# First layer by halves and second layer's first scores by pieces of the keys in a two-layer transformer kernel

**Trace summary.** One profiled execution on the slowest core, in us unless ns is written; L12 is line 12 of the kernel. 1 busy time (PEld: TensorE's weight loads), 2 busy tenths in 40 slices (PEclk: granted clock), 3 DMA queues, 4 the chain that ended last, 5 costly groups with the idle time before them and its releaser, 6 DMA issues.

```text
span 194.4 us, 3959 instructions; the slowest of 8 cores (188.0 to 194.4 us)
## 1 busy us (share of the span) xinstructions
PE 169.5 (87%) x1245; PEld 126.8 (65%) x1245; DVE 117.7 (61%) x347; ACT 93.9 (48%) x212; POOL 54.4 (28%) x92
## 2 busy tenths in 40 slices
PE   7419995998199999999978999599999999999993
PEld 3114663975157786775666789488598678679751
DVE  5872929690468997736462198289489569620031
ACT  3001560463014585797074436255597379379520
POOL 8970000368455212320109103900030000000011
PEclk9856999699879999999996999789999999999997
DMA  5940043289940000000135119400000000000000
GB/s 128 263 155 0 0 94 73 57 136 282 337 165 3 0 5 0 3 0 3 29 99 175 48 19 162 126 0 3 2 3 0 3 0 2 30 0 0 3 0 27
DMA packets 7699, 11.85 MB, mean 61 GB/s; under 512 B 1384, under 2 KB 5112, under 8 KB 7424
## 3 DMA queue, kind: packets, MB, share of 16 engines
q1 hardware_dynamic: 7536, 11.47, 22.7%
q10 hardware_dynamic: 144, 0.13, 0.2%
HBM read 9.20 MB, written 0.29 MB: 49 GB/s over the span
## 4 chain that ended last, share of the span: by engine, by line
PE 57%; SPq 16%; DMA 12%; DVE 8%; issue 3%; ACT 1%; POOL 1%; DVEq 0%; ACTq 0%; POOLq 0%
PE bank L730 11%; SPq L625 11%; PE bank L748 10%; PE bank L714 10%; SPq L636 5%; PE bank L807 5%; DMA x_mid<-in_places 5%; PE bank L798 4%; PE bank L790 3%; PE bank L669 3%; DVE xn L997 3%; DMA expert_rows<-ohT 3%; DMA k_heads<-k_rows 2%; PE warm_ps L661 2%; PE bank L757 2%
## 5 line engine op out<-in xcount | busy, mean ns | idle before, releaser
L874 ACT ACTIVATE probs<-bank 128x512 f32<-128x512 f32 (+1 forms) x112 | 55.8, 571 | 36.5 <-PE bank L730 28.0
L714 PE MATMUL bank<-k_heads,q_rows 128*128 128x512 f32 (+3 forms) x128 | 47.9, 437 | 5.0 <-issue 2.6
L1073 DVE TENSOR_REDUCE row_max<-bank 128x1 f32<-128x512 f32 x64 | 40.1, 683 | 13.2 <-PE bank L714 13.0
L730 PE MATMUL bank<-q_maxed,k_heads 128*128 128x256 f32 x224 | 42.5, 306 | 4.8 <-DVE xn L1088 4.8
L730 PEld LDWEIGHTS bank<-q_maxed,k_heads 128*128 128x128 f32 x224 | 35.3, 196 | 9.4 <-issue 6.9
L1070 DVE CUSTOM_DVE_ANT_0 bank<-bank,in_second_s 128x256 f32<-128x256 f32 (+2 forms) x64 | 29.6, 519 | 7.9 <-PE bank L714 7.9
L714 PEld LDWEIGHTS bank<-k_heads,q_rows 128*128 128x128 f32 x128 | 23.4, 201 | 10.5 <-issue 8.2
L748 PE MATMUL bank<-probs,v_ext 128*32 128x256 f32 (+1 forms) x448 | 25.3, 367 | 0.3 <-ACT probs L874 0.2
L1150 POOL CAST max_part<-row_max 128x8 fp32r<-128x8 f32 x16 | 3.2, 200 | 79.1 <-DVE row_max L1073 46.2
L1167 POOL TENSOR_TENSOR spread<-xnT,spread 128x256 f32<-128x256 f32 (+1 forms) x24 | 21.3, 913 | 11.2 <-DMA spread<-expert_rows 11.2
L798 PE MATMUL bank<-spread,in_w_s 128*128 128x256 f32 x64 | 19.2, 402 | 2.0 <-issue 2.0
(11 more groups left out here) (119 smaller groups left out, 185.1 us busy)
## 6 DMA issues: line engine op xcount, KB each, us to landing
spread<-expert_rows SPq DMA_DIRECT2D x8, 256.0 KB, 7.6
in_w_s<-in_w SPq DMA_DIRECT2D x2, 1024.0 KB, 13.9
spread<-expert_rows SPq DMA_DIRECT2D x16, 128.0 KB, 6.3
k_heads<-k_rows SPq DMA_DIRECT2D x16, 64.0 KB, 2.0
k_heads<-k_rows SPq DMA_DIRECT2D x32, 32.0 KB, 2.7
in_second_s<-in_second SPq DMA_DIRECT2D x1, 645.5 KB, 9.4
in_rope_s<-in_rope SPq DMA_DIRECT2D x1, 512.0 KB, 7.5
in_expert_s<-in_expert SPq DMA_DIRECT2D x1, 512.0 KB, 10.2
```

Of the source, the lines that this page charges most:

```text
L714: mm = pe.matmul(bank[:, c:c + n], q_rows[:, g, P * qb:P * qb + P], k_heads[:, g, m, 0:n], start=True, stop=True)
L730: mm = pe.matmul(bank[:, c:c + queries(t, q0)], k_heads[:, g, m, P * kb:P * kb + P], q_maxed[:, g, q0:HCOLS * (t + 1)], start=True, stop=True)
L874: nc.scalar.activation(probs_of(l, g, t)[:, i, m, 0:n], W.bank(step)[:, 0:n], ACT.Exp, scale=1.0 / SQRT_DK)\
L1073: ins = dve.tensor_reduce(most, scores, AX.X, ALU.max)
```

**Starting point.**

| | us |
|---|---|
| median of 2 runs | 199.13 (198.91 to 199.34) |
| the profiled execution | 196.14 |
| its span, slowest core (core 2) | 194.4 |
| spans of the eight cores | 188.0 to 194.4 |
| PE busy (fillers among it, L661) | 169.5 (19.6) |
| DVE, ACT, POOL busy | 117.7, 93.9, 54.4 |

**Task.**

```python
xn = layernorm(x)
s = L0_attn(xn)      # rope on q and k, causal softmax(q k' / sqrt(8)) v, @ Wo.T
g = silu(L0_ffn(xn)) # xn + expert_w[argmax(xn @ gate_w.T)] @ xn, 8 experts
x = x + s * g
xn = layernorm(x)
s = L1_attn(xn)      # biases, scores + slope[h] * (k - q), softmax over all keys, @ Wo.T + bo
g = silu(L1_ffn(xn)) # top 2 of 8 experts, each relu(xn @ W1[e]) @ W2[e], weighted
x = x + s * g
```

**Modification.** The first layer's projections, rotations, splits and "sel" steps go by halves of the tokens, and its scores of the first half of queries wait for the first half of keys alone. Keys are written from the bank into `k_heads` by ScalarE, four activations of 32 partitions each, everywhere in the first layer, for the first half of the second layer, and for the first group of its second half; the other three groups go by four DMAs together. ScalarE instead of GpSimd clears `k_heads` and sets the second layer's ones. The second layer's scores of the first half of queries are made by halves of the keys, each half waiting only for its own keys; two partial maxima are joined by one more VectorE operation per group. In the first layer TensorE adds the queries to the transposed maxima in the bank and ScalarE copies the sum out. `places` is loaded ahead of `expert0` and no longer among the late loads; up to three banks may hold outputs and four expert sums. The constants and ranks of the model are new, so the order of steps on every engine changes.

```diff
-S_PARTS = ([[[(1, 0), (0, 256)]], [[(3, 0)], [(2, 0)]]], [[[(HALF * t + n, 0)] for n in range(HALF)] for t in HALVES])
+
+S_PARTS = ([[[(1, 0), (0, 256)]], [[(3, 0)], [(2, 0)]]], [[[(n, HCOLS * n) for n in range(HALF)] for _ in HALVES], [[(HALF + n, 0)] for n in range(HALF)]])
...
+def sel_reader(n, g):
+    return DVE if n == "q" and g == 0 else ACT_E
+
+
+def max_reader(l):
+    return DVE if l else ACT_E
+
+
+def placed_at_once(l, n, g, t):
+
+    return n == "k" and (l == 0 or t == 0 or g == 0)
+
+
 def keys_of(l, qb):
     return P * (qb + 1) if l == 0 else SEQ
+
+
+def by_piece(l, t):
+    return l == 1 and t == 0
+
+
+def key_pieces(l, t):
+
+    return HALVES[:t + 1] if l == 0 else HALVES
...
-LOADED = {"x0": 3.2, "x1": 3.4, "qk": 4.8, "rope": 6.8, "rows": 7.8, "gatev": 8.1, "expert0": 12.0, "second": 10.1,
-          "places": 34.0, "w1": 38.0, "w2": 42.0}
+LOADED = {"x0": 3.9, "x1": 4.2, "qk": 5.2, "rope": 7.9, "rows": 9.0, "gatev": 10.3, "second": 12.0, "places": 13.0,
+          "expert0": 14.0, "w1": 45.0, "w2": 50.0}
...
-WARM_GAP = 0.344
+WARM_GAP = 0.378
...
-SLACK = {PE: 0.004, ACT_E: 0.0, DVE: 0.042, POOL: 0.017, SP: 0.0}
-STICK = 0.0
+SLACK = {PE: 0.0, ACT_E: 0.0, DVE: 0.096, POOL: 0.0, SP: 0.0}
+STICK = 0.28
...
-                    columns = [keys_of(l, qb) for qb, _ in blocks]
-                    add(step, base + (MEMBERS * i + m) / len(S_PARTS[l][t]), rows + follow("s", step), (PE, COLUMN * sum(columns)),
+                    columns = [SEQ] if by_piece(l, t) else [keys_of(l, qb) for qb, _ in blocks]
+                    early = RANK["early"] if by_piece(l, t) and i == 0 else 0
+                    add(step, base + m + i / len(S_PARTS[l][t]) - early, rows_for(i) + follow("s1" if by_piece(l, t) and i else "s0", step),
+                        (PE, COLUMN * sum(columns)),
                         (DVE, sum(0.106 + 0.001 * c for c in columns) + 0.14 if l == 0 else 0.69))
...
         **{k: "W" for k in ("xnT", "proj", "gate", "v", "ohT", "sel", "mT", "oT", "onT", "wo", "h", "gT")}}
 BANKS = 7
-MOST = {"S": 3, "T": 3, "W": 4, "O": 2, "Y": 2}
...
+    "places": (("places", SEQ),),
     "expert0": (("expert0", E * D),),
-    "places": (("places", SEQ),),
     "w1": (("w1", E * F),),
     "w2": (("w2", E * F),),
 }
 
 
-LATE = ("places", "w1", "w2")
+LATE = ("w1", "w2")
 
 
...
         part = {(n, p): sb(f"{n}_{p}", [P, SEQ], F32R) for n in "qk" for p in ("hi", "lo")}
-        q_rows, k_rows = (sb(n, [P, GROUPS, SEQ], F32R) for n in ("q_rows", "k_rows"))
+        q_rows, k_rows = sb("q_rows", [P, GROUPS, SEQ], F32R), sb("k_rows", [P, GROUPS, HCOLS], F32R)
         k_heads = sb("k_heads", [P, GROUPS, MEMBERS, SEQ], F32R)
         q_maxed = sb("q_maxed", [P, GROUPS, SEQ], F32R)
         v_ext = [sb(f"v_ext{l}", [P, NBLK, HEADS, ROWS]) for l in LAYERS]
         row_max = sb("row_max", [P, GROUPS, NBLK, MEMBERS])
+        piece_max = sb("piece_max", [P, len(HALVES), GROUPS, HALF, MEMBERS])
         max_part = sb("max_part", [P, GROUPS, NBLK, MEMBERS, ROWS], F32R)
...
@@ -613,16 +657,15 @@
                     for n in LATE:
                         sp.dma_start(packed[n][:], packs[n]).then_inc(loaded[n], 16)
                 if kind == "kz":
-                    g, t = step[2:]
-                    c = piece_cols(l, t)
-                    sp.wait_ge(*W.emptied(("sel", l, "k", g, t)))
-                    if l == 0:
-                        sp.wait_ge(*heads_zeroed.at(("zero", 0, g)))
-                    else:
+                    t = step[2]
+                    c = piece_cols(1, t)
+                    moved = [g for g in range(GROUPS) if not placed_at_once(1, "k", g, t)]
+                    sp.wait_ge(*W.emptied(last_of(ACT_E, [("sel", 1, "k", g, t) for g in moved])))
+                    for g in moved:
                         sp.wait_ge(*W.filled(last_of(PE, [("st", 0, g, 1, i, m) for i in range(len(T_PARTS[0][1])) for m in range(MEMBERS)])))
                     for m in range(MEMBERS):
                         rows = slice(ROWS * m, ROWS * m + ROWS)
-                        sp.dma_start(k_heads[rows, g, m, c].bitcast(F32), k_rows[rows, g, c].bitcast(F32)).then_inc(k_moved[l, g, t], 16)
+                        sp.dma_start(k_heads[rows, moved[0]:, m, c].bitcast(F32), k_rows[rows, moved[0]:].bitcast(F32)).then_inc(k_moved, 16)
                 else:
                     t, e = step[2:]
...
                 elif kind == "proj":
                     n, t = step[2:]
                     pe.wait_ge(loaded["second" if l else "qk"], 16)
-                    for h in HALVES if l == 0 else (t,):
-                        pe.wait_ge(*W.emptied(("xnT", l, h)))
+                    pe.wait_ge(*W.emptied(("xnT", l, t)))
                     W.take(pe, step)
-                    w, c = col[f"w{n[0]}{l}" + n[1:]], piece_cols(l, t)
+                    w, c = col[f"w{n[0]}{l}" + n[1:]], cols_of(t)
                     pe.matmul(bank[:, c], w, xnT[l][:, c], start=True, stop=True).then_inc(full, 1)
...
@@ -705,13 +747,16 @@
                 elif kind == "s":
                     t, h, i = step[2:]
                     g, m = divmod(h, MEMBERS)
-                    pe.wait_ge(*W.emptied(("sel", l, "q", g, t if l else 0)))
-                    for piece in PIECES[l]:
-                        pe.wait_ge(k_moved[l, g, piece], 16 * MEMBERS)
+                    pe.wait_ge(*W.emptied(("sel", l, "q", g, t)))
+                    for piece in (i,) if by_piece(l, t) else key_pieces(l, t):
+                        if placed_at_once(l, "k", g, piece):
+                            pe.wait_ge(*W.emptied(("sel", l, "k", g, piece)))
+                        else:
+                            pe.wait_ge(k_moved, 16 * MEMBERS)
                     W.take(pe, step)
                     for qb, c in S_PARTS[l][t][i]:
-                        n = keys_of(l, qb)
-                        mm = pe.matmul(bank[:, c:c + n], q_rows[:, g, P * qb:P * qb + P], k_heads[:, g, m, 0:n],
+                        keys = cols_of(i) if by_piece(l, t) else slice(0, keys_of(l, qb))
+                        mm = pe.matmul(bank[:, c:c + keys.stop - keys.start], q_rows[:, g, P * qb:P * qb + P], k_heads[:, g, m, keys],
                                        start=True, stop=True)
                     mm.then_inc(full, 1)
                 elif kind == "mT":
@@ -720,7 +765,10 @@
                     W.take(pe, step)
                     for n in range(HALF):
                         mm = pe.matmul(bank[:, P * n:P * n + P], max_part[:, g, HALF * t + n].rearrange("p m r -> p (m r)"), identr[:],
-                                       start=True, stop=True)
+                                       start=True, stop=l == 1)
+                        if l == 0:
+                            q0 = P * (HALF * t + n)
+                            mm = pe.matmul(bank[:, P * n:P * n + P], identr[:], q_rows[:, g, q0:q0 + P], start=False, stop=True)
                     mm.then_inc(full, 1)
                 elif kind == "st":
...
-                        nc.scalar.copy(part[n, "hi"][:], rope_a[n]).then_inc(hi_done.sem, 1)
+                        nc.scalar.copy(part[n, "hi"][:, c], rope_a[n][:, c]).then_inc(hi_done.sem, 1)
                     else:
...
-                    c = piece_cols(l, t)
+                    c = cols_of(t)
                     act.wait_ge(*W.filled(step))
-                    if n == "k":
-                        act.wait_ge(loaded["rows"], 16)
-                        if l == 1:
-                            act.wait_ge(k_moved[0, g, 0], 16 * MEMBERS)
-                        ins = nc.scalar.activation(k_rows[:, g, c], W.bank(step)[:, c], ACT.Identity, bias=col["minus_rows"])
-                    elif l == 0:
+                    if n == "q" and l == 0:
                         ins = nc.scalar.copy(q_rows[:, g, c], W.bank(step)[:, c])
-                    else:
+                    elif n == "q":
                         act.wait_ge(*slope_step.at(("slopes", 1)))
                         act.wait_ge(*W.emptied(("mT", 0, g, t)))
                         ins = nc.scalar.activation(q_rows[:, g, c], W.bank(step)[:, c], ACT.Identity, bias=slope_col[:, g:g + 1])
+                    else:
+                        act.wait_ge(loaded["rows"], 16)
+                        if not placed_at_once(l, n, g, t):
+                            ins = nc.scalar.activation(k_rows[:, g], W.bank(step)[:, c], ACT.Identity, bias=col["minus_rows"])
+                        else:
+                            if l == 0:
+                                act.wait_ge(*heads_zeroed.at(last_of(ACT_E, [("zero", 0, g, i) for i in range(2)])))
+                            else:
+                                act.wait_ge(*W.filled(last_of(PE, [("st", 0, g, 1, i, m) for i in range(len(T_PARTS[0][1])) for m in range(MEMBERS)])))
+                            for m in range(MEMBERS):
+                                rows = slice(ROWS * m, ROWS * m + ROWS)
```

(98 more changed lines are left out.)

66 lines of the change are left out of this document (33 added, 33 removed), and 10 rows, old and new, of the table RANK.

**Estimate beforehand.** No single engine was taken to bound the kernel where the change acts; waits set three stretches before TensorE's busy middle. The terms 4.5 + 2 + 4 + 6 - 2 = 14.5 us off gave 184.5 us, range 177 to 191.

**After the run.**

| | before | after |
|---|---|---|
| median, us | 197.82 (194.29 to 205.83, 10 runs) | 188.56 (187.59 to 189.07, 11 runs) |
| span of the profiled execution, us | 194.4 | 186.7 |
| ScalarE busy, us | 93.9 | 126.8 |

What follows compares the result with a forecast made beforehand.

Steps and rivals of the forecast that it cites:

- the three places: Three stretches set by waits before TensorE's busy middle of each layer: the start, the table of places, the second-layer turn.
- The start: Start of the first layer: 4.5 us off for the normalising, another 2 us before the first scores.
- 4.5 us for the normalising: First layer's start: VectorE's 6.01 us normalising and GpSimd's memsets hold each other up; clearing on ScalarE saves 4.5 us.
- 2 us for halves and straight placement: Before the first scores: keys go straight from the bank, queries and keys by halves, saving another 2 us.
- The table of places: It lands at 51 us with VectorE waiting; loading it early returns 4 of TensorE's 5.5 us idle in 42 to 53 us.
- The turn: Turn to the second layer: scores needing only the first piece of keys fill TensorE's fillers and idle time, saving 6 us.
- the 8 from which I took my 6: Most that early scores could fill at the second-layer turn: 8 us; 6 counted, as scores still wait for ScalarE.
- the term for added work, "- 2": 16 added TensorE products for the maxima, with narrower score products, cost some 2 us; about fifty short ScalarE placements are added.
- the 10.5 that I had counted up to there: The savings ahead of the second layer: 4.5 us normalising, 2 us halves and straight placement, 4 us table of places.

**Why the prediction was right in its direction and too large in its size.**

I predicted 184.5 us with a range of 177 to 191, against 188.56 us measured (ratio to the time before 0.961, interval 0.957 to 0.966). The direction and the three places were right; the sum, 14.5 us, was about twice what the two profiled executions show, 7.7 us. It was also taken off 199.13 us, a median of two runs; ten more gave 197.82, and by these medians the gain is 9.3 us (3.9% by the ratio). The main cause of the measured gain is that three waits are gone: VectorE's beside GpSimd's memsets at the start, the one for the table of places, and the one for all keys at the turn to the second layer. Undone one at a time in the changed kernel they cost 2.9, 4.7 and 5.2 us (191.4, 193.3 and 193.7 us instead of 188.56). These don't add up to the gain, as the change pays part of them back in work on ScalarE and TensorE.

- **The start, predicted 4.5 us for the normalising and 2 us for halves and straight placement.** The first scores came 5.8 us earlier, 22.1 us instead of 27.9. VectorE's normalising fell from 6.01 to 1.30 us once GpSimd's memsets were gone. With only the clears and ones put back on GpSimd it took 6.08 us again, the first scores began at 25.4 us and the kernel took 191.4 us: 3.3 us of the 5.8 are the clears', 2.5 the halves' and the straight placement's. But ScalarE, which took the clears over, runs them for 7.7 us ahead of the copy of the transposed activations, and TensorE waits 3.0 us for that copy. I had left that wait out. I had also read the normalising as held by two memsets up to 11.7 us; it ended only behind a third, of the second layer's ones, which ran from 11.61 to 13.42 us.
- **Why the two engines hold each other.** The Trainium skill, "SBUF — State Buffer", section "SBUF: two separate sides", calls the port pair that GpSimd shares with some of VectorE's operations an exclusive lock, which the one that starts first holds for its whole instruction while the other blocks, and says that ScalarE never waits for it. By that rule clears on ScalarE leave VectorE alone. The trace agrees: two normalising operations of 0.34 us at other times took 5.3 us together beside the memsets, and 1.30 us for four beside ScalarE's clears.
- **The table of places, predicted 4 us.** With late loading put back alone the kernel took 193.3 us, 4.7 us more. The size holds in this kernel; the reason is another. VectorE no longer waited for the load as it did before (6.0 us), but ran its slope operations while GpSimd multiplied, 5.9 us for what takes 1.4, and TensorE stood 3.1 us for it. That this makes up all of the 4.7 us isn't shown.
- **The turn, predicted 6 us.** The first second-layer scores moved from 110.5 to 85.8 us, and with whole keys put back (and their layout moved early) the kernel took 5.2 us more: the mechanism held. The size held only on the slowest core, where the part behind the second layer's first projection took 105.7 us instead of 110.7. There the idle and filler time, which the scores were to fill, fell by 3.0 us and not by 6; the other 2.0 us are products that took less time. On the mean of the eight cores that part gained 1.7 us. Only two cores of the kernel before, the slowest among them, had stood 2.4 and 2.8 us for key copies between 120 and 125 us; the 2.4 us were part of the 8 from which I took my 6.
- **The step that failed is the term for added work, "- 2", in the sum "4.5 + 2 + 4 + 6 - 2".** It covered 16 products on TensorE and put some fifty ScalarE placements at about nothing. With one placement of four kept in the second layer (three heads of a group then use old keys) the kernel took 184.6 us, 3 to 4 us less. With one of four kept in the first layer (three heads' keys stay zero) it took 186.5 us, 2.1 us less, though there the two ratios' intervals overlap, and the next wait, GpSimd's for expert rows, took over at 40 to 44 us. So the placements cost some 5 to 6 us if the two add up, which wasn't run. The products cost more than 2 us as well: up to the second layer's first projection TensorE lost 8.2 us of idle and filler time, but its real products took 5.5 us more, and 2.7 us were left of the 10.5 that I had counted up to there (4.5 on the mean of the eight cores).
- **The clock isn't what ate the early gain.** From the first scores to the second layer's first projection the granted clock was 0.94 on the slowest core of either kernel. One core of the changed kernel (core 3) had 1.00 there; its products still took 58.1 us against 55.0 before, and it came to the mark at 79.6 us, where the eight cores came at 79.4 to 81.0.
- **Why placements are dear.** ScalarE's load grew by 33 us. A placement of 32 partitions by 256 takes 0.47 us, as long as a whole 128 by 256 with the same bias (0.47 us for `k_rows`). The Trainium skill, "ScalarE: Activation LUTs", section "What ACT_TABLE_LOAD costs", gives a formula in the columns for an activation with a bias operand on 128 partitions, which makes an estimated 0.49 us for 256; the trace agrees within 0.02 us, for 32 partitions as well. In 28 to 32 us ScalarE is busy 3.88 of 4 us, TensorE only 2.59; with the first layer's placements thinned TensorE is busy 4.00 of 4 us there. At the turn, four placements stand ahead of the copy of the first layer's last outputs, which comes 0.8 us later than before the change in spite of the earlier start.
- **What the clock costs at the turn.** It fell to 0.50 in 92 to 96 us of the changed kernel. In the kernel with only the first layer thinned, four cores kept 1.00 there and took 104.3 to 104.4 us from the second layer's first projection to the end, and three whose clock fell took 104.9 to 105.5 us, so the estimate is about 1 us.
- **What stays open.** How the 5.5 us of added product time divide among the 16 added products, the narrower ones and the clock, and how much of the 5.2 us with whole keys is an order that wasn't tuned for them. Nor was it tested whether the thinned kernels' other values change their times.

**What to carry to other kernels.**

Terms for waits taken away early in a kernel don't add up to a gain at the end: count for each how much is left at the next hand-over, and give the moved work a price of its own, on the engine that takes it, slice by slice and not by its share of the span (ScalarE went from 48% to 68% overall, but to 97% in the stretches that mattered). Before a wait on the slowest core is counted in full, look whether the other cores have it: the 2.4 us in front of a late key copy stood on two cores of eight. Work cut into pieces by partitions costs ScalarE full price per piece, so four placements of 32 partitions cost four full ones. When a part of a change is undone to price it, look first whether the generated order is still sound: the same pieces priced 19.5 us with a spoiled order and 5.2 us with a mended one.

**What the runs showed of the hardware.**

- VectorE's wait beside GpSimd isn't bounded by one GpSimd instruction: in the kernel before, two operations recorded from 8.23 to 13.56 us ended only after three memsets on GpSimd in a row (8.13 to 13.42 us). Small VectorE operations of 0.16 to 0.22 us took 0.55 to 1.2 us each beside GpSimd's multiplications and masks.

```profile
8.23 5.33 DVE L997 TENSOR_SCALAR xn<-x_in,ln_mv,ln_rstd 128x128 f32<-128x128 f32 x2
11.61 1.81 POOL L1135 MEMSET v_ext<- 128x2048 f32 x1
```

- How busy TensorE was in the stretches just before doesn't tell whether its clock falls. After 3.62 and 3.13 of 4 us busy it fell to 0.50 in the changed kernel. In one execution of the kernel with the first layer's placements thinned, cores 1 and 6 were both busy 4.00 of 4 us in 80 to 84 us and 2.92 in 84 to 88; core 1 (below) then fell to 0.50, core 6 stayed at 1.00.

```profile
84.00:88.00 4.00, 2.92 (x19) 2.13 (x17) 3.50 (x10) 3.88 (x10) 0.00 (x0) 0.90 0.00 0
88.00:92.00 4.00, 4.00 (x17) 3.46 (x16) 2.19 (x6) 2.98 (x7) 0.00 (x0) 0.50 0.00 2
```
